# A third wave of small tables by one-hot look-up in every block, an even plan of gathers, and a re-ordered opening

### Which function is being tuned?

```python
e = jnp.stack([tbl_0[ids[:, 0]], ..., tbl_39[ids[:, 39]]], axis=1)     # 2048 x 40 x 32
iidx, jidx = jnp.triu_indices(40, k=1)
z = jnp.einsum('bpd,pde,bpe->bp', e[:, iidx], bilinear, e[:, jidx])   # 2048 x 780
h = jnp.concatenate([z, dense_ctx], axis=1)
h = jnp.maximum(h @ W_top1 + b_top1, 0.0)                            # 512
h = jnp.maximum(h @ W_top2 + b_top2, 0.0)                            # 256
return h @ W_top3
```

### What does the change do?

Every block now has three hot waves, so blocks 3 to 7 have seven waves of gathers instead of eight. From block 1 on, a gather is planned to start at an even pace towards the turn that needs it, at most 0.43 steps after the one before, from step 14 on; the gathers of block 0 wait for no step. Eighteen one-hots of block 1 are made by ScalarE (the distance of id and place, then relu of one less it) in place of VectorE. In the opening, VectorE makes five one-hots, not ten, ahead of the first split of the tables, and the ids of the later blocks and one more split come ahead of the first products; the second wave's look-ups go place by place.

```diff
-ALL_HOT = (0, 1, 2)
+ALL_HOT = tuple(range(NB))
...
-GATHER_EVERY, LANDS_IN = 0.43, 3.0
-FREE_WAVES = 3
+GATHER_EVERY, LANDS_IN = 0.43, 2.5
+FREE_UNTIL = 14
...
+BY_SCALAR = range(hot_slot(1, 1, 0), hot_count(2))
...
-            if n == 0 and j < FREE_WAVES:
-                t = -2.0
-            elif n == 0:
-                a, b = [turned["turn", 0, j - d] if j - d >= FREE_WAVES - 1 else -1.0 for d in (2, 1)]
-                t = a + (b - a) * i / count if a >= 0 else -1.0
+        for _ in range(BT * len(cold(n)[j])):
+            if n == 0:
+                t = -1.0
             else:
-                free = turned[("turn", *waves[k - RING])]
-                t = max(t + GATHER_EVERY, free + 0.5)
+                every = min((turned["turn", *waves[m]] - LANDS_IN - t) / (last[m] - len(at)) for m in range(k, len(waves)))
+                t = max(t + min(every, GATHER_EVERY), turned["turn", *waves[k - RING]] + 0.5)
...
-                        elif start == -1.0:
-                            pool.wait_ge(s_used, sum(PLACES[h[2]] for h in HEAD if h[0] == "hot"))
...
+            def distances(v):
...
+                        last = act.activation(apart[:, v % 2, q0:q1, :], idb[0:HP, n % 2, GF * i + q0:GF * i + q1, :],
+                                              ACT.Abs, bias=minus[per][:, t:t + 1])
...
+            def one_hot(v):
...
+                        last = act.activation(one[:, v % HOT_RING, q0:q1, :], apart[:, v % 2, q0:q1, :],
+                                              ACT.Relu, bias=1.0, scale=-1.0)
...
-            for v in range(10):
+            for v in range(5):
                 one_hot(v)
             rest(*rests[0])
-            one_hot(10)
+            one_hot(5)
             rest(*rests[1])
-            one_hot(11)
+            one_hot(6)
+            one_hot(7)
             rest(*rests[2])
-            one_hot(12)
-            one_hot(13)
+            one_hot(8)
+            one_hot(9)
             rest(*rests[3])
-            one_hot(14)
-            one_hot(15)
+            for v in range(10, FIRST_SLOTS):
+                one_hot(v)
+            dve.wait_ge(s_rest_idx, DMA)
+            ids_fp32()
+            rest(*rests[4])
             for n in range(NB):
                 for w in range(NS):
                     for h in range(2):
                         products(n, w, h)
                     if (n, w) == (0, 0):
-                        dve.wait_ge(s_rest_idx, DMA)
-                        ids_fp32()
-                        rest(*rests[4])
-                    if (n, w) == (0, 1):
                         rest(*rests[5])
```

More of the change, by code:

```diff
@@ L307, with by_vector @@
 FIRST_SLOTS = HOT_RING
+BY_SCALAR = range(hot_slot(1, 1, 0), hot_count(2))
+def by_vector(v):
+    return v - min(max(v - BY_SCALAR.start, 0), len(BY_SCALAR))
 def tensor_work(s):
@@ L339, in hot_steps @@
         behind = max(behind, 0) + PRODUCTS - tensor_work(s)
-        while v < len(used) and (v < HOT_RING or used[v - HOT_RING] <= s):
+        if v == BY_SCALAR.start:
+            v = BY_SCALAR.stop
+        while v < len(used) and v not in BY_SCALAR and (v < hot_count(2) or s > NS) and (v < HOT_RING or used[v - HOT_RING] <= s):
             _, i, t = hot_place(v)
@@ L347, in hot_steps @@
             v += 1
-    assert all(u < 0 or a < u for a, u in zip(at, used))
+    made = 0
+    for v in BY_SCALAR:
+        at[v] = max(SPREAD_BY + made // 2, used[v - HOT_RING] + 1)
+        made = max(made + 1, 2 * (at[v] - SPREAD_BY) + 1)
+    assert all(u < 0 or a < u for a, u in zip(at, used)), list(zip(at, used))
     return at
@@ L359, in gather_steps @@
     turned.update({what: float(s) for s, step in enumerate(ITEMS) for what in step if what[0] == "turn"})
+    last = [sum(BT * len(cold(a)[b]) for a, b in waves[:k + 1]) for k in range(len(waves))]
     at, t = [], 0.0
@@ L362, in gather_steps @@
         if (n, j) == (1, 0):
-            t = 0.0
-        count = BT * len(cold(n)[j])
-        for i in range(count):
-            if n == 0 and j < FREE_WAVES:
-                t = -2.0
-            elif n == 0:
-                a, b = [turned["turn", 0, j - d] if j - d >= FREE_WAVES - 1 else -1.0 for d in (2, 1)]
-                t = a + (b - a) * i / count if a >= 0 else -1.0
-            else:
-                free = turned[("turn", *waves[k - RING])]
-                t = max(t + GATHER_EVERY, free + 0.5)
+            t = float(FREE_UNTIL)
+        for _ in range(BT * len(cold(n)[j])):
+            if n == 0:
+                t = -1.0
+            else:
+                every = min((turned["turn", *waves[m]] - LANDS_IN - t) / (last[m] - len(at)) for m in range(k, len(waves)))
+                t = max(t + min(every, GATHER_EVERY), turned["turn", *waves[k - RING]] + 0.5)
             at.append(t)
-        assert n == 0 and at[-1] < turned["turn", n, j] or at[-1] + LANDS_IN <= turned["turn", n, j], (n, j, at[-1], turned["turn", n, j])
+        assert n == 0 and t < turned["turn", n, j] or t + LANDS_IN <= turned["turn", n, j] + 0.01, (n, j, t, turned["turn", n, j])
     return at
@@ L427, in tower @@
         count = {per: sb(f"count{per}", [HP, per], F32) for per in sorted(set(PER.values()))}
+        minus = {per: sb(f"minus{per}", [HP, per], F32) for per in count}
+        apart = sb("apart", [HP, 2, GF, BLK], BF16)
         one = sb("one", [HP, HOT_RING, GF, BLK], BF16)
@@ L452, in tower @@
         s_hot = sem("s_hot")
+        s_apart = sem("s_apart")
+        s_scalar_hot = sem("s_scalar_hot")
         s_used = sem("s_used")
@@ L534, in spread_ids @@
                 if n > 1:
-                    sp.wait_ge(s_hot, hot_count(n - 1))
+                    sp.wait_ge(s_hot, by_vector(hot_count(n - 1)))
+                if n > 2:
+                    sp.wait_ge(s_scalar_hot, len(BY_SCALAR))
                 sp.dma_start(idb[:, n % 2, GF * i:GF * (i + 1), :],
@@ L596, in _ @@
                           allow_small_or_imprecise_dtypes=True).then_inc(s_count, 1)
+            for per, tile in minus.items():
+                pool.iota(tile[:, :], pattern=[[-1, per]], base=0, channel_multiplier=-per,
+                          allow_small_or_imprecise_dtypes=True).then_inc(s_count, 1)
             starts = gather_steps()
@@ L669, in look_up_first, with place @@
                 at = PASS["hot", 0, i]
-                for part in range(3):
-                    pe.wait_ge(s_cast, casts.index((i, part)) + 1)
-                    for t in range(PLACES[i]):
[L673 to L682, removed]
+                def place(t, part):
+                    v = hot_slot(0, i, t)
+                    if part == 0:
+                        pe.wait_ge(s_hot, v + 1)
+                    for q, f in enumerate(HOT[i]):
+                        c = TAB_AT[f] + t * D
+                        last = pe.matmul(stage(at)[D * q:D * (q + 1), :], parts[:, part, c:c + D], one[:, v, q, :],
+                                         start=t == 0 and part == 0, stop=t == PLACES[i] - 1 and part == 2,
+                                         skip_group_check=True)
+                    if part == 2:
+                        last.then_inc(s_used, 1)
+                if i == 0:
+                    for part in range(3):
+                        pe.wait_ge(s_cast, casts.index((i, part)) + 1)
+                        for t in range(PLACES[i]):
+                            place(t, part)
+                else:
+                    pe.wait_ge(s_cast, casts.index((i, 2)) + 1)
+                    for t in range(PLACES[i]):
+                        for part in range(3):
+                            place(t, part)
             def look_up(n, i, half):
@@ L691, in look_up @@
                     v = hot_slot(n, i, t)
-                    pe.wait_ge(s_hot, v + 1)
+                    if v in BY_SCALAR:
+                        pe.wait_ge(s_scalar_hot, v + 1 - BY_SCALAR.start)
+                    else:
+                        pe.wait_ge(s_hot, by_vector(v) + 1)
                     for part in range(3):
@@ L857, in spread @@
                                wide_ids(i).rearrange("p b c -> p (b c)"), ACT.Copy).then_inc(s_spread, 1)
+            def distances(v):
+                n, i, t = hot_place(v)
+                if v == BY_SCALAR.start:
+                    act.wait_ge(s_count, len(count) + len(minus))
+                    act.wait_ge(s_idb[n % 2], (n + 1) // 2 * len(HOT) * DMA)
+                if v - 2 >= BY_SCALAR.start:
+                    act.wait_ge(s_scalar_hot, v - 1 - BY_SCALAR.start)
+                for q0, q1, per in spans(i):
+                    if t < per:
+                        last = act.activation(apart[:, v % 2, q0:q1, :], idb[0:HP, n % 2, GF * i + q0:GF * i + q1, :],
+                                              ACT.Abs, bias=minus[per][:, t:t + 1])
+                last.then_inc(s_apart, 1)
+            def one_hot(v):
+                _, i, t = hot_place(v)
+                act.wait_ge(s_apart, v + 1 - BY_SCALAR.start)
```

(21 more changed lines are left out.)

### What did one profiled run look like?

One profiled execution on the slowest core, in us unless ns is written; L12 is line 12 of the kernel. 1 busy time (PEld: TensorE's weight loads), 2 busy tenths in 40 slices (PEclk: granted clock), 3 DMA queues, 4 the chain that ended last, 5 costly groups with the idle time before them and its releaser, 6 DMA issues.

```text
span 679.6 us, 24807 instructions
## 1 busy us (share of the span) xinstructions
PE 649.2 (96%) x11178; PEld 389.9 (57%) x11178; DVE 552.9 (81%) x661; ACT 179.9 (26%) x438; POOL 472.6 (70%) x502
## 2 busy tenths in 40 slices
PE   6598999999999999999999999999999899999998
PEld 5355555556655565556655566545655456555556
DVE  6687998789999999778987889867997677878870
ACT  5532214111152114312332113411152122421012
POOL 7677777777777777777777777777777777777000
PEclk9889999999999999999999999989999899999999
DMA  5232436111121111211121111211110111111000
GB/s 143 57 93 46 118 80 166 18 16 14 16 64 15 15 16 15 63 16 15 16 63 15 15 17 16 62 15 15 16 16 16 15 16 16 16 15 16 2 2 0
DMA packets 28290, 23.19 MB, mean 34 GB/s; under 512 B 11753, under 2 KB 24473, under 8 KB 28185
## 3 DMA queue, kind: packets, MB, share of 16 engines
q0 software_dynamic: 15616, 8.03, 8.9%
q1 hardware_dynamic: 11954, 13.08, 6.6%
q10 hardware_dynamic: 616, 0.51, 0.3%
HBM read 21.53 MB, written 0.05 MB: 32 GB/s over the span
## 4 chain that ended last, share of the span: by engine, by line
PE 82%; DVE 7%; POOL 3%; issue 3%; ACT 2%; DMA 2%; ACTq 1%; DVEq 0%; POOLq 0%
PE Y L723 28%; PE ZH L742 26%; PE ZH L768 16%; PE ZH L697 6%; DVE one L957 3%; POOL rows L615 3%; PE ZH L660 3%; DVE prod L988 3%; DMA rows<-tbl,idx 2%; PE Y L777 1%; ACT xcols L846 1%; PE Y L678 1%; DVE tab L943 1%; PE Y L786 1%; ACTq L518 0%
## 5 line engine op out<-in xcount | busy, mean ns | idle before, releaser
L615 POOL DMA_INDIRECT rows<-tbl,idx x488 | 471.1, 965 | 153.5 <-issue 129.0
L988 DVE TENSOR_TENSOR prod<-Y,xcols 128x1024 f32<-128x1024 f32 x336 | 395.2, 1219 | 83.9 <-PE Y L723 82.0
L723 PE MATMUL Y<-xcols,mats 32*128 32x256 f32 (+1 forms) x3712 | 234.9, 398 | 3.5 <-ACT xcols L846 3.5
L742 PE MATMUL ZH<-prod,sel 128*32 128x256 f32 x3200 | 220.3, 387 | 1.2 <-ACT h L876 0.9
L723 PEld LDWEIGHTS Y<-xcols,mats 32*128 32x128 f32 (+1 forms) x3712 | 151.6, 170 | 88.5 <-issue 78.3
L846 ACT ACTIVATE xcols<-ZH 32x256 f32<-32x256 f32 (+3 forms) x219 | 82.5, 377 | 249.2 <-PE ZH L660 174.5
L742 PEld LDWEIGHTS ZH<-prod,sel 128*32 128x32 f32 x3200 | 88.4, 109 | 80.6 <-issue 33.9
L768 PE MATMUL ZH<-z,w_sb 128*32 128x256 f32 x1568 | 106.9, 384 | 0.0
L869 ACT ACTIVATE z<-ZH 128x256 f32<-128x256 f32 x56 | 21.5, 384 | 219.3 <-PE ZH L768 194.7
L957 DVE TENSOR_SCALAR one<-idb,count 125x1024 bf16<-125x1024 f16 (+1 forms) x182 | 76.8, 469 | 3.1 <-ACT idb L856 2.7
L768 PEld LDWEIGHTS ZH<-z,w_sb 128*32 128x32 f32 x1568 | 51.5, 111 | 34.6 <-issue 1.4
(11 more groups left out here) (48 smaller groups left out, 138.8 us busy)
## 6 DMA issues: line engine op xcount, KB each, us to landing
rows<-tbl,idx POOLq DMA_INDIRECT x488
idb<-ids_turned SPq DMA_DIRECT2D x21, 256.0 KB
mats<-m_wide SPq DMA_DIRECT2D x16, 192.0 KB, 2.4
w_sb<-w SPq DMA_DIRECT2D x7, 256.0 KB
tab<-tbl SPq DMA_DIRECT2D x6, 112.0 KB
w_sb<-w SPq DMA_DIRECT2D x1, 512.0 KB
tab<-tbl ACTq DMA_DIRECT2D x4, 112.0 KB
mats<-m_wide SPq DMA_DIRECT2D x5, 64.0 KB
```

The source lines that it names most:

```text
L615: pool.indirect_dma_start(out=rows[:, slot, t, D * q:D * (q + 1)], out_offset=None, in_=tables[f], in_offset=bass.IndirectOffsetOnAxis(ap= ...
L723: last = pe.matmul(Y[p0:p1, bank, cols], mats[D * r:D * (r + 1), u * P + p0:u * P + p1], xcols[D * r:D * (r + 1), n % 2, UNITS[u][1], :], ...
L742: last = pe.matmul(Z[D * q:D * (q + 1), :], sel[:, GF * (SPAN - 1 - o):GF * (SPAN - 1 - o) + 32], prod[:, (2 * s + bank_of(k, q) // 2) % P ...
L988: dve.tensor_tensor(prod[:, half, :, :].rearrange("p b (u c) -> p b u c", c=BLK), Y[:, pair:pair + 2, :].rearrange("p b (u c) -> p b u c", ...
```

### How long did it take before?

| what | value |
|---|---|
| median of three runs | 679.56 us (678.59 to 680.6) |
| the profiled execution: its own time, its span | 681.35 us, 679.6 us |
| TensorE busy | 649.2 us (96%) |
| VectorE busy | 552.9 us (81%) |
| GpSimd busy | 472.6 us (70%) |
| ScalarE busy | 179.9 us (26%) |
| gathers, line 615 | 488, 471.1 us busy, 965 ns each |
| turns, line 660 | 112 matmuls, 24.4 us busy |
| look-ups, line 697 | 1668 matmuls, 55.3 us busy |
| VectorE 68 to 102 us | 16.49 and 16.45 us busy of 17 each |
| GpSimd 284 to 367 us | 66 gathers, 62.88 us busy of 83 |

### Faster or slower?

Change in run time: +2.5%.

The kernel after takes 696.96 us (median of eight runs; 696.27 to 698.62) beside 680.16 us of the one before: ratio 1.0248, 95% interval 1.0234 to 1.0262, so it is 16.8 us slower. The forecast was 679 us, 671 to 687. The profiled execution took 699.47 us, 2.5 us above the median; its span is 697.7 us.

What follows compares the result with a forecast made beforehand. TensorE was taken to bound the kernel from block 1 on. A steady part 7 to 11 us longer and an opening 8 to 11 us shorter nearly cancel against 680.16 us before: 679 us, range 671 to 687 us.

Steps and rivals of the forecast that it cites:

- longer steady part: From block 1 on: added look-ups less the idle time and clock dips won back, 7 to 11 us longer.
- shorter opening: Before the steady part: earlier table splits, turned ids and first sums, and fewer one-hots on VectorE, 8 to 11 us gained.
- a gain of 1 or 2 us: Around 70 to 100 us: ScalarE takes 18 one-hots off VectorE, which is 97% busy, worth 1 or 2 us.
- way to the other side: Opening gives only 3 us (late gathers in block 0, one-hots holding up columns), look-ups cost full 4 us: 687 us.
- the added look-ups: Blocks 3 to 7: 108 matmuls replace a turn on TensorE, 3 to 4 us per block, 15 to 20 us over five.
- waits for rows and a low clock: Blocks 3 to 7: with 40 of 488 gathers gone, idle time and clock dips nearly vanish, 8 to 9 us back.
- the first sums: Opening: the sums that came at 35.6 us before should come about 8 us earlier.
- part of that is lost again: Opening: some of the first sums' 8 us goes to waiting for rows not yet landed; no size given.

### Why was the prediction wrong?

The prediction was 679 us, on the ground that a longer steady part and a shorter opening would nearly cancel; measured were 697.0 us against 680.2.

**The main cause: ScalarE's 18 one-hots, which the prediction had as a gain of 1 or 2 us, cost 13 us.** With these one-hots back on VectorE and all else of the change kept, the kernel took 684.0 us. The step that failed was to price them by what they took off VectorE (97% busy from 68 to 102 us) alone. That they could hold up ScalarE's copies of columns stood only in the prediction's way to the other side, without a size. A one-hot took VectorE one operation of some 0.48 us on 125x1024; on ScalarE it is two, 1.14 and 1.04 us, or on halves two of 0.71 and two of 0.61 us (the last two one-hots have one half each): 38.1 us in 44. In between stand copies of 0.38 us, which move the columns of a turn that the next step's multiply needs. In the kernel after, the columns of one turn were ready at 86.9 us, their copy began at 95.0, and TensorE stood 7.6 us; at another turn it stood 3.4 us. In all, multiply waited 14.2 us for such copies instead of 3.5. TensorE's clock followed: granted 0.80 and 0.70 from 68 to 102 us, with groups of 16 matmuls at 2.1 us instead of 1.16.

For the most part it is where they stand that costs, not the work. Ten one-hots on ScalarE ahead of the copies of two turns gave 690.6 us; the same ten moved behind those copies, with ScalarE as full, gave 686.3 us, near the 684.0 without any. What is left of the price there (2.3 us by the medians) is within the noise of these runs. The page "PSUM — Partial Sum Buffer" of the Trainium skill (section Engine vs sequencer instructions) says that ScalarE's queue is strict first in, first out; by that rule a copy can't pass a one-hot, and the trace agrees (95.0 us for the copy above). The page "ScalarE: Activation LUTs" (Rules for kernel authors) advises VectorE for relu and the like, per element up to about three times faster in bf16; no run here has relu on both engines. It also budgets about 0.3 us and 0.83 ns per element for an operation of ScalarE; 1024 elements make 1.15 us by an estimate from that page, and the trace has 1.14 and 1.04 us.

**The third wave: the cost was right, the return larger than forecast.** The prediction had 15 to 20 us for the added look-ups and 8 to 9 us back from waits for rows and a low clock, 7 to 11 us net. The 108 added matmuls take 9.62 - 5.98 = 3.64 us in a block (look-ups of a stretch of 83 us, after and before), less 0.44 us for the turn: 3.2 us, and blocks 2 to 4 grew from 76.7 us to about 80. (The look-ups for a block run at the end of the one before.) Five times that is 16 us. Back came 10.7 us by the pace of the last blocks before (80.9, 81.1 and 74.4 us, where 76.7, 76.7 and 72.3 would be the pace without the loss, an estimate from blocks 2 to 4 before and from the last block after). Net 5.3 us by this sum; measured with all one-hots on VectorE, 684.0 us with the wave looked up and 679.0 us with it gathered, other things equal, 5.0 us. It was the 40 gathers fewer that removed the late waits, not the even plan: with the plan and eight waves a block, TensorE was still only 80.24 us busy of 83 at clock 0.98; with seven it was 82.81 at 1.00.

**The opening: 2 to 4 us where 8 to 11 were forecast, 1 or 2 of them from ScalarE's one-hots.** The order changed as foreseen. TensorE's first multiply began 2.7 us earlier (22.4 us against 25.1), the turned ids ended at 29.4 us against 33.9. But the first sums, forecast 8 us earlier, came 2.2 us earlier, at 33.4 us. They stand behind a turn, and its rows landed only at 32.4 us: GpSimd had issued gathers one after another since 3.3 us. The prediction put this down as "part of that is lost again" and didn't work out the gathers' times. The first four waves of block 0 are 18 gathers; at 1.25 us each from 3.3 us, and 2.4 us to land, their rows would be there at 27.0 us. But several gathers took 1.3 to 2.05 us, for a reason that stays open, and the last of the 18 began at 29.95 us, which made it 32.4. Leaving out the gate won nothing here: in the kernel before, where GpSimd stood 3.6 us at it, the same gather began at 29.89 us. Without ScalarE's one-hots the gain at the end of block 0 was 3.9 us, and the whole kernel with opening and plan alone came to 0.9975 of the time before (0.9959 to 0.9991), 1.7 us less.

**Putting it together.** 679.0 us for opening and plan alone, 5.0 us more with the third wave and 13 us more with ScalarE's one-hots lead to the 697 us; each is the difference of one measured time to the next. Taken in the other order the two costs are 14.7 us (693.7 us with ScalarE's one-hots and two waves, against 679.0) and 3.2 us, so ScalarE's part is the large one either way. The prediction's strongest way to the other side named late gathers in block 0, columns held up by ScalarE's one-hots and look-ups at 4 us a block. The first two came, the look-ups took 3.2 us net of the turn. It put them at 687 us because it gave no size to the second.

**Open.** In the profile of the kernel after, another 2.4 us is lost at the first turn of block 1: its last gather took 4.95 us to land, TensorE waited 1.7 us, and the clock was 0.89 for 16 us. With all one-hots on VectorE nothing was lost there; in the profiled run of the kernel with ten clear of the turns it was. The stall in block 0 alone does not bring it: with blocks 3 to 7 gathering their third wave again and ScalarE's one-hots kept, the stall was as long and nothing was lost there. The profiled execution is 2.5 us longer than the median, so the loss may be that execution's own; this stays open. That the third wave costs 5.0 us without ScalarE's one-hots and 3.2 us with them is a difference within the noise.

### What carries over to other kernels?

An engine that is idle three quarters of the time can still be the wrong place for more work, if what it does now is short and someone waits for each piece: look at who waits behind a new instruction in that queue and by when, before looking at the engine's mean load. Work that must go there belongs right behind an urgent copy, not ahead of one. When a wait is taken out of an opening, work out the time of the next thing waited for; it bounds the gain.

### What was not expected of the hardware?

- VectorE's one-hot on 125x1024 took some 0.48 us, ScalarE's two operations for the same took 2.18 us together, 4.5 times as long.
- Waits of 3.4 and 7.6 us on TensorE cost more than themselves: the 16 matmuls after each ran at 1.2 GHz, 2.1 us instead of 1.16. After a wait of 3.3 us, with ten one-hots ahead of the turns, the first 16 still took 1.16 us and the slow ones came behind them.
- The kernel with ten one-hots just clear of the turns spread over 7 us in nine runs, where the one with none on ScalarE spread over 2.2 us in five and the kernel before over 4.6 us in fourteen. That copies which end just in time let small shifts decide whether TensorE idles is a guess; only one of the nine was profiled.
